# A gated graph network on one core: gates ahead of the next rows' work in the first steps, the fourth group two steps later, the end in halves

## The chip, the cores and the metric

One core of one Trainium2 chip runs the whole program. Times are device microseconds of one execution. The number that counts is the median of several executions; profiles come from one further execution, taken by the hardware profiler.

## The reference, cut to what matters

64 graphs of 128 nodes with 128 features each pass through a normalisation, a ReLU and three layers of a gated graph network; the input is added at the end.

```python
def _gru_cell(inp, h, w_ih, w_hh, b_ih, b_hh):
    gi = inp @ w_ih.T + b_ih
    gh = h @ w_hh.T + b_hh
    i_r, i_z, i_n = jnp.split(gi, 3, axis=-1)
    h_r, h_z, h_n = jnp.split(gh, 3, axis=-1)
    r = jax.nn.sigmoid(i_r + h_r)
    z = jax.nn.sigmoid(i_z + h_z)
    n = jnp.tanh(i_n + r * h_n)
    return (1.0 - z) * n + z * h
A = (adj != 0).astype(x.dtype)
h = jnp.maximum(_layernorm(x, axis=-1), 0.0)
h0 = h
for i in range(3):
    m = jnp.einsum('bnd,de->bne', h, weight[i])
    aggr = jnp.einsum('bst,bsd->btd', A, m)
    h = _gru_cell(aggr, h, w_ih, w_hh, b_ih, b_hh)
return x + h
```

## The kernel before, in words

**Steps.** The 64 graphs are cut into 16 groups of four (512 columns of a tile of 128 partitions). A step is one layer of one group, written (layer, group), and there are 48. The list `order` (lines 34 to 38) says in which order they run: (0,0) (0,1) (0,2) (1,0) (1,1) (0,3) (2,0) (1,2) (2,1), and from the tenth step on in turns (0,i) (1,i-1) (2,i-2). Steps are numbered from 0, so (0,3) is step 5. States are held transposed (features on partitions).

**What a step does.** TensorE turns the group's state back to rows where the layer is above 0 (`transpose4`, line 855), ScalarE copies that to `nat` (505), TensorE multiplies it by the mask of the graph's edges into `ps_g` (903), ScalarE and VectorE split the product into a high and a low part (`g_hi` 523, `g_lo` 697). The state is split in the same way (`h_hi` 569, `h_lo` 399 on GpSimd). Then come 18 matmuls of 512 columns, three for each product of a high and a low part (910, 911, 912): into `ps_hn`, `ps_r`, `ps_in` and `ps_z`. The gates follow: `r` (529, ScalarE), the reset product (706, VectorE), the candidate's input (712, VectorE), tanh (554, ScalarE, result in `ps_n`), `z` (535, ScalarE), the difference h - n (719, VectorE), its product with z (393, GpSimd), and the new state (725, VectorE).

**Slots.** Each engine has its own stream of instructions, written slot by slot by a function `slot(s, it)`. Slot s holds the matmuls of step s, and on the other engines `r`, reset product and tanh of step s and `z`, difference, product and new state of step s-1. On TensorE the order in a slot is: `ps_hn`, an "early" transpose, `ps_r`, the aggregate of the next step, a "late" transpose, `ps_in`, `ps_z`. An aggregate waits for `nat_done`, which stands in ScalarE's stream behind tanh and `z` of the step before. The transpose of (1,g) needs the new state of (0,g).

**The next rows' work.** Groups from 3 on get their first state by way of memory. Each has four stages, placed some slots ahead of the group's first step by `stage_slot` (STATISTICS 8, NORMALISE 6, SQUARES 4, TAKE 2): row statistics and mask (VectorE, with the power -1/2 on GpSimd), the scaled ReLU in two halves of two instructions (489, ScalarE), a transposition of 32x32 squares (686, VectorE) that the queue of SP sends to `bounce` and back in the right places (311, 314), and the split of what came back (517 ScalarE, 406 GpSimd). In a slot these stages stand ahead of the gates on VectorE, and one of the two halves of the ReLU stands ahead of `r` on ScalarE. For group 3 the slots are 1, 2, 3 and 4 (`THIRD`).

**Loop.** Slots 0 to 10 are written out, slots 11 to 28 are three rounds of a loop of six slots, and the rest is written out again (`FIRST`, `PERIOD`, `ROUNDS`). Loads of x and adj for group g+2 are issued by SP once statistics and mask of group g are done.

**The end.** Results of layer 2 leave by 32x32 transposition on VectorE (733), addition of x on GpSimd (420) and four transfers of 64 KB for each group (307), up to group 12. Groups 13 and 14 are turned by TensorE into `ps_t`, VectorE adds x (`late_residual`, 761) and SP stores 256 KB (317). The last step (2,15) is worked in two halves of 256 columns: VectorE's input (739), ScalarE's two tanh (561) and then two `z` (540), VectorE's two differences (747), two products (752), two sums (755), TensorE's transposes (886), the late residual of group 14, and VectorE's two residuals (768). One transfer of 256 KB stores it (365).

## Time and profile before

| | us |
|---|---|
| median of 3 executions | 288.03 |
| lowest, highest | 287.19, 288.27 |
| the profiled execution | 286.88 |
| span of its instructions | 285.1 |
| TensorE busy (share of the span) | 272.2 (95%) |
| VectorE busy | 211.3 (74%) |
| ScalarE busy | 192.6 (68%) |
| GpSimd busy | 154.5 (54%) |

The chain that ended last runs 81% of the span on TensorE and 7% on VectorE. TensorE's granted clock is at full speed in all slices but the last. A share of the span is a mean over three stages that differ: the first 50 us, the middle, and the last 10 us.

### The profile page before, as it was taken

To read this page: it belongs to the slowest core of one execution; us is meant where nothing else is said; L and a number is where in the kernel's file an instruction comes from. 1 tells how busy PE (TensorE), PEld (TensorE's weight loads), DVE (VectorE), ACT (ScalarE), POOL (GpSimd) and SP (SyncE) were. 2 spreads that over 40 slices of the span, in tenths; PEclk is the share of its full clock that TensorE was granted. 3 is DMA by queue.
4 is the path that set the end of the run, shared out by engine and by line. 5 is a ranking of instruction groups with operands and counts; after the bars stand their busy time and mean duration, and the time that the engine had idled before them with its cause. 6 is when DMAs were issued, how large, how long until landed. Compare 5 with 4: busy or idle time off the path is not lost.

```text
span 285.1 us, 5138 instructions
## 1 busy us (share of the span) xinstructions
PE 272.2 (95%) x1437; PEld 227.0 (80%) x1437; DVE 211.3 (74%) x463; ACT 192.6 (68%) x345; POOL 154.5 (54%) x130
## 2 busy tenths in 40 slices
PE   7895998999999999999999999999999999999991
PEld 7683686888888888888888888888888888888880
DVE  3968876695977877886987877788667775665575
ACT  3673885867668686867678686866877747656632
POOL 2533547365274858466464857465745756543530
PEclk9999999999999999999999999999999999999996
DMA  8392051405025163534527163533416064220023
GB/s 214 90 219 79 1 127 57 113 0 140 10 68 121 42 107 110 94 90 96 124 64 156 40 108 113 88 97 84 66 51 98 37 110 80 32 37 2 2 39 109
DMA packets 104740, 23.65 MB, mean 83 GB/s; under 512 B 83984, under 2 KB 103056, under 8 KB 104720
## 3 DMA queue, kind: packets, MB, share of 16 engines
q1 hardware_dynamic: 103920, 23.02, 37.3%
q10 hardware_dynamic: 800, 0.39, 0.5%
q8 instruction: 9, 0.15, 0.2%
q14 instruction: 11, 0.09, 0.1%
HBM read 15.80 MB, written 7.60 MB: 82 GB/s over the span
## 4 chain that ended last, share of the span: by engine, by line
PE 81%; DVE 7%; DMA 3%; issue 3%; ACT 3%; POOL 1%; SPq 1%; DVEq 0%; ACTq 0%; POOLq 0%
PE ps_g L903 14%; PE ps_r L910 7%; PE ps_r L912 7%; PE ps_r L911 7%; PE ps_z L912 7%; PE ps_z L910 7%; PE ps_z L911 7%; PE ps_t L855 5%; PE ps_hn L910 4%; PE ps_in L910 3%; PE ps_hn L912 3%; PE ps_in L911 3%; PE ps_in L912 3%; PE ps_hn L911 3%; DMA x_all<-in_x_dram 1%
## 5 line engine op out<-in xcount | busy, mean ns | idle before, releaser
L393 POOL TENSOR_TENSOR zd<-z,zd 128x512 f32<-128x512 f32 x47 | 60.1, 1279 | 48.4 <-DVE zd L719 48.1
L706 DVE SCALAR_TENSOR_TENSOR rh<-ps_hn,bh,r 128x512 f32<-128x512 f32 x48 | 36.0, 751 | 47.9 <-ACT r L529 43.4
L399 POOL TENSOR_TENSOR h_lo<-h,h_hi 128x512 fp32r<-128x512 f32 x30 | 38.9, 1297 | 44.5 <-ACT h_hi L569 44.5
L554 ACT ACTIVATE ps_n<-rh,bi 128x512 f32<-128x512 f32 x47 | 32.5, 692 | 16.0 <-DVE rh L712 16.0
L569 ACT CAST h_hi<-h 128x512 fp32r<-128x512 f32 x30 | 18.6, 622 | 34.2 <-DVE h L725 34.1
L529 ACT ACTIVATE r<-ps_r,b_rz 128x512 f32<-128x512 f32 x48 | 32.9, 686 | 10.1 <-PE ps_r L912 9.9
L719 DVE TENSOR_TENSOR zd<-h,ps_n 128x512 f32<-128x512 f32 x46 | 31.5, 684 | 10.2 <-ACT ps_n L554 7.7
L903 PEld LDWEIGHTS ps_g<-mask_all,nat 128*128 128x128 f32 x256 | 33.0, 191 | 5.3 <-ACT nat L505 3.1
L903 PE MATMUL ps_g<-mask_all,nat 128*128 128x128 f32 (+1 forms) x256 | 34.2, 276 | 1.0 <-ACT nat L505 1.0
L697 DVE TENSOR_TENSOR g_lo<-ps_g,g_hi 128x512 fp32r<-128x512 f32 x48 | 33.0, 689 | 1.9 <-ACT g_hi L523 1.7
L523 ACT CAST g_hi<-ps_g 128x512 fp32r<-128x512 f32 x48 | 28.1, 585 | 8.2 <-PE ps_g L903 8.2
L712 DVE TENSOR_TENSOR rh<-ps_in,rh 128x512 f32<-128x512 f32 x47 | 32.0, 681 | 0.0
L725 DVE TENSOR_TENSOR h<-ps_n,zd 128x512 f32<-128x512 f32 x45 | 30.7, 682 | 1.4 <-POOL zd L393 1.3
L535 ACT ACTIVATE z<-ps_z,b_rz 128x512 f32<-128x512 f32 x47 | 31.5, 670 | 0.0
L489 ACT ACTIVATE relu_nat<-x_all,minus_mean,rstd 128x128 f32<-128x128 f32 (+1 forms) x52 | 22.8, 491 | 2.4 <-DVE minus_mean L661 1.5
L420 POOL TENSOR_TENSOR x_squares<-h_squares,x_squares 128x512 f32<-128x512 f32 x13 | 16.8, 1296 | 11.7 <-DMA x_squares<-in_x_dram 11.7
L910 PE MATMUL ps_in<-g_hi,v_hi 128*128 128x512 f32 x48 | 22.9, 478 | 0.0
L386 POOL TENSOR_TENSOR rstd<-var_eps,half_power 128x4 f32<-128x4 f32 x16 | 16.5, 1031 | 9.6 <-DVE var_eps L650 9.6
L855 PE MATMUL ps_t<-ident,h 128*128 128x128 f32 x128 | 19.4, 274 | 2.0 <-DVE h L725 2.0
L910 PE MATMUL ps_hn<-h_hi,whh_hi 128*128 128x512 f32 x48 | 19.2, 400 | 1.5 <-DVE h_lo L692 1.5
L910 PE MATMUL ps_r<-h_hi,whh_hi 128*128 128x512 f32 x48 | 19.5, 406 | 0.0
L910 PE MATMUL ps_r<-g_hi,v_hi 128*128 128x512 f32 x48 | 19.0, 396 | 0.0
(117 smaller groups left out, 631.4 us busy)
## 6 DMA issues: line engine op xcount, KB each, us to landing
x_all<-in_x_dram SPq DMA_DIRECT2D x16, 256.0 KB, 3.0
adj_raw<-in_adj_dram SPq DMA_DIRECT2D x16, 256.0 KB, 3.3
x_squares<-in_x_dram SPq DMA_DIRECT2D x52, 64.0 KB, 2.3
bounce<-relu_squares SPq DMA_DIRECT2D x13, 256.0 KB, 2.0
h<-bounce SPq DMA_DIRECT2D x52, 64.0 KB, 2.6
out_dram<-x_squares SPq DMA_DIRECT2D x52, 64.0 KB, 2.0
out_dram<-out_rows SPq DMA_DIRECT2D x2, 256.0 KB, 2.5
out_dram<-relu_nat SPq DMA_DIRECT2D x1, 256.0 KB, 2.6
```

The lines of the kernel that those rows point to most:

```text
L393: pool.tensor_tensor(zd[st.ring][:, :], z_sb[st.ring][:, :], zd[st.ring][:, :], ALU.mult) \
L399: pool.tensor_tensor(h_lo[st.l + 1][st.parity][:, :], state(st.l + 1, st)[:, :], h_hi[st.l + 1][st.parity][:, :].bitcast(f32), ALU.subtract) \
L529: act.activation(r_sb[st.ring][:, :], ps_r[:, :], ACT.Sigmoid, bias=b_rz[:, 0:1]).then_inc(r_done[st.l], 1)
L554: act.activation(ps_n[st.n % 2][:, :], rh[st.ring][:, :], ACT.Tanh, bias=bi[:, 2:3]).then_inc(n_done[st.l], 1)
L697: dve.tensor_tensor(g_lo[st.ring][:, :], ps_g[:, :], g_hi[st.ring][:, :].bitcast(f32), ALU.subtract) \
L706: dve.scalar_tensor_tensor(out=rh[st.ring][:, :], in0=ps_hn[:, :], scalar=bh[:, 2:3], in1=r_sb[st.ring][:, :], op0=ALU.add, op1=ALU.mult). ...
L712: dve.tensor_tensor(rh[st.ring][:, :], ps_in[:, :], rh[st.ring][:, :], ALU.add).then_inc(pre_done[st.l], 1)
L855: ins = pe.transpose(dst[:, b * P:(b + 1) * P], src[:, b * P:(b + 1) * P], ident[:, :])
L903: ins = pe.matmul(ps_g[:, cols], rows[:, cols], mask_all[:, bass.ds(st.g * COLS + b * N, N)], start=True, stop=True)
L910: pe.matmul(ps[:, cols], w_hi[:, rows], a_hi[:, cols], start=start, stop=False)
L911: pe.matmul(ps[:, cols], w_hi[:, rows], a_lo[:, cols], start=False, stop=False)
L912: return pe.matmul(ps[:, cols], w_lo[:, rows], a_hi[:, cols], start=False, stop=stop)
```

## The change

Four things change together.

**Order of steps.** (0,3) and (1,2) change places in the list: the order opens (0,0) (0,1) (0,2) (1,0) (1,1) (1,2) (2,0) (0,3) (2,1). Group 3 takes its state in slot 6 instead of 4. Group 5's NORMALISE moves from slot 6 to 7 and its TAKE from slot 10 to 11. A spare buffer also holds the state (2,2). Slots 0 to 12 are now written out, the loop has two rounds (slots 13 to 24).

**Order in the first slots.** In slots 1 to 3 (on VectorE in slot 8 too) VectorE does difference, statistics, reset product, then shift and squares, then the split of the aggregate, the new state and the candidate's input, and only then mask and aggregated statistics. ScalarE does `r` and the splits ahead of the first half of the ReLU, and tanh ahead of the second. In slots 3 and 6 tanh also goes ahead of `h_hi`. The weights' third part `v_hi[2]`, `v_lo[2]` moves from the head of slot 1 to behind the gates. Group 2's first state is stored behind its aggregate's split.

**End.** Group 13 leaves by VectorE's 32x32 transposition, GpSimd and four transfers, as the groups before it. Group 14 is turned by TensorE, copied by ScalarE, added by GpSimd and stored from ScalarE's queue. In slot 47 the last candidate's input goes ahead of the new state of step 46.

**Last step.** Each half has its own two banks. ScalarE does tanh and `z` of the first half, then of the second, and `z` stays in PSUM, written in place. VectorE does product and sum half by half. The first half is stored from ScalarE's queue, the second from SP's.

```diff
-    order = [(0, 0), (0, 1), (0, 2), (1, 0), (1, 1), (0, 3), (2, 0), (1, 2), (2, 1)]
+    order = [(0, 0), (0, 1), (0, 2), (1, 0), (1, 1), (1, 2), (2, 0), (0, 3), (2, 1)]
-    THIRD = {STATISTICS: 1, NORMALISE: 2, SQUARES: 3, TAKE: 4}
+    FIRST_STAGES = {(3, STATISTICS): 1, (3, NORMALISE): 2, (3, SQUARES): 3, (3, TAKE): 6, (4, STATISTICS): 2,
+                    (5, NORMALISE): 7, (5, TAKE): 11}
-    FIRST = 3 * L + 2
+    FIRST = 4 * L + 1
-        SPARE = [(1, 2), (2, F)]
+        SPARE = [(1, 2), (2, 2), (2, F)]
-        Z_BANKS, OUT_BANKS = [ps_z, ps_g], [ps_hn, ps_in]
+        N_BANKS, Z_BANKS, OUT_BANKS = [ps_n[FINAL.n % 2], ps_r], [ps_z, ps_g], [ps_hn, ps_in]
...
@@ gpsimd @@
+                opening = 1 <= s <= 3
+                if not opening:
+                    for st in first_steps(s, it, STATISTICS):
+                        inverse_deviation(st)
                 for st in leaving(s, it):
                     residual(st)
+                if s == FINAL.n:
+                    residual(Step(s - 2, it))
+                if s == FINAL.n + 1:
+                    late_residual(Step(s - 2, it))
                 for st in gates(s - 1, it):
                     if st.l < L - 1:
                         state_lo(st)
+                if opening:
+                    for st in first_steps(s, it, STATISTICS):
+                        inverse_deviation(st)
...
@@ scalar @@
+            def final_gates(st):
+                free_candidate(st)
                 for k, cols in enumerate(HALVES):
                     act.wait_ge(pre_done[st.l], st.g + 1 + k)
+                    act.activation(N_BANKS[k][:, cols], rh[st.ring][:, cols], ACT.Tanh, bias=bi[:, 2:3]) \
                         .then_inc(n_done[st.l], 1)
+                    act.wait_ge(z_made[st.l], st.g + 1 + k)
+                    act.activation(Z_BANKS[k][:, cols], Z_BANKS[k][:, cols], ACT.Sigmoid, bias=b_rz[:, 1:2]) \
+                        .then_inc(z_done[st.l], 1)
...
-                if s == 1:
-                    v_part_hi(2)
...
+                if s == 1:
+                    take_transposed(EARLY[2])
                 for st in prepared(s, it, "aggregate", "late"):
                     aggregate_hi(st)
+                if s == 1:
+                    first_state(EARLY[2])
+                    v_part_hi(2)
+                if opening:
+                    for st in first_steps(s, it, NORMALISE):
+                        normalise(st, 0)
...
+                behind = [Step(s - 1, it)] if s in (at[(0, 2)] + 1, at[(1, 2)] + 1) else []
                 for st in gates(s - 1, it):
-                    if st.l < L - 1:
+                    if st.l < L - 1 and not behind:
                         state_hi(st)
                 for st in gates(s, it):
...
                         candidate(st)
+                for st in behind:
+                    state_hi(st)
+                if opening:
+                    for st in first_steps(s, it, NORMALISE):
+                        normalise(st, 1)
+                if s == FINAL.n + 1:
+                    late_rows(Step(s - 2, it))
+                if s == FINAL.n + 2:
+                    store_half()
+                    store_late(Step(s - 3, it))
...
@@ vector @@
+                opening = s in (1, 2, 3, at[(0, TURNED)] + 1)
-                if s == 1:
-                    v_part_lo(2)
-                for st in first_steps(s, it, STATISTICS):
-                    row_statistics(st)
-                    mask(st)
-                    aggregate_statistics(st)
-                for st in first_steps(s, it, NORMALISE):
-                    shift(st)
-                for st in first_steps(s, it, SQUARES):
-                    square_rows(st)
+                if not opening:
+                    for st in first_steps(s, it, STATISTICS):
+                        row_statistics(st)
+                    statistics_and_mask()
+                    shift_and_squares()
...
                     if st.n != FINAL.n:
                         difference(st)
+                if opening:
+                    for st in first_steps(s, it, STATISTICS):
+                        row_statistics(st)
                 for st in gates(s, it):
                     reset_product(st)
-                if s == FINAL.n:
-                    late_residual(Step(s - 2, it))
                 first_states_lo("early")
...
+                if opening:
+                    shift_and_squares()
+                if s == 1:
+                    new_state(EARLY[0])
                 for st in prepared(s, it, "aggregate", "late"):
                     aggregate_lo(st)
+                if s == FINAL.n:
+                    final_candidate_input(FINAL)
                 for st in gates(s - 1, it):
+                    if st.n not in (0, FINAL.n):
+                        new_state(st)
+                if s == 1:
+                    v_part_lo(2)
...
+                if s == FINAL.n - 1:
+                    square_state(Step(s - 1, it))
+                if opening:
+                    statistics_and_mask()
```

## Rows read from the trace of the kernel before

**Rows 1.** Stages: us, then busy us and instructions by engine, clock, DMA share, GB/s.

```profile
22.90:51.60 28.70, 24.10 (x123) 18.36 (x121) 22.25 (x50) 19.14 (x36) 15.73 (x13) 1.00 0.26 69
51.60:275.00 223.40, 223.40 (x1188) 188.61 (x1187) 168.03 (x342) 158.43 (x279) 129.67 (x104) 1.00 0.37 77
```

**Rows 2.** Waits of TensorE, whole span: us in total, times, longest us.

```profile
PE ps_t L855 <- DVE h L725: 2.0, 2, 1.4
...
PE ps_g L903 <- ACT nat L505: 1.0, 3, 0.3
```

**Rows 3.** Timeline, opening: start us, us, engine line operation [idle before <-releaser].

```profile
19.04 0.69 ACT L554 ACTIVATE ps_n<-rh,bi 128x512 f32<-128x512 f32 x1 [0.18 <-DVE rh L712]
...
24.85 0.47 PE L910 MATMUL ps_hn<-h_hi,whh_hi 128*128 128x512 f32 x1 [1.54 <-DVE h_lo L692]
...
27.23 0.66 PE L855 MATMUL ps_t<-ident,h 128*128 128x128 f32 x4 [1.45 <-DVE h L725]
...
27.69 0.86 DVE L629 BATCH_NORM_STATS2 stats<-x_all 128x6 f32<-128x128 f32 x4
...
28.47 1.02 DVE L637 TENSOR_SCALAR mask_all<-adj_raw 128x512 f32<-128x512 int32 x1
...
29.41 0.37 DVE L647 BATCH_NORM_AGGREGATE mean_var<-stats 128x2 f32<-128x6 f32 x4
...
41.26 1.05 PE L903 MATMUL ps_g<-mask_all,relu_nat 128*128 128x128 f32 x8
...
41.64 0.62 ACT L517 CAST h_hi<-h 128x512 fp32r<-128x512 f32 x1 [0.30 <-DMA h<-bounce]
...
45.67 0.66 PE L855 MATMUL ps_t<-ident,h 128*128 128x128 f32 x4 [0.54 <-DVE h L725]
```

**Rows 4.** Timeline, the end.

```profile
275.55 0.75 DVE L706 SCALAR_TENSOR_TENSOR rh<-ps_hn,bh,r 128x512 f32<-128x512 f32 x1 [0.55 <-ACT r L529]
...
276.81 0.68 DVE L725 TENSOR_TENSOR h<-ps_n,zd 128x512 f32<-128x512 f32 x1
277.41 0.75 DVE L739 TENSOR_TENSOR rh<-ps_in,rh 128x256 f32<-128x256 f32 x2
277.92 0.87 ACT L561 ACTIVATE ps_n<-rh,bi 128x256 f32<-128x256 f32 x2 [2.46 <-DVE rh L739]
...
279.29 0.79 DVE L752 TENSOR_TENSOR zd<-z,zd 128x256 f32<-128x256 f32 x2
...
280.66 0.68 DVE L761 TENSOR_TENSOR out_rows<-ps_t,x_all 128x512 f32<-128x512 f32 x1
...
282.03 0.37 SPq L365 DMA_DIRECT2D out_dram<-relu_nat  x1
```

**Rows 5.** Timeline, slot 7's first matmul, and ScalarE in slots 8 and 9.

```profile
57.13 0.39 PE L910 MATMUL ps_hn<-h_hi,whh_hi 128*128 128x512 f32 x1
...
67.94 0.69 ACT L554 ACTIVATE ps_n<-rh,bi 128x512 f32<-128x512 f32 x1
68.57 0.67 ACT L535 ACTIVATE z<-ps_z,b_rz 128x512 f32<-128x512 f32 x1
69.14 0.86 ACT L489 ACTIVATE relu_nat<-x_all,minus_mean,rstd 128x128 f32<-128x128 f32 x2
```

**Rows 6.** Costliest groups: xcount, busy us, mean ns, idle before and releaser.

```profile
L393 POOL TENSOR_TENSOR zd<-z,zd 128x512 f32<-128x512 f32 x47 | 60.1, 1279 | 48.4 <-DVE zd L719 48.1
```

**Rows 7.** The chain that ended last: start us, us on the chain, what.

```profile
53.86 0.89 PE ps_g L903 x8
54.75 0.44 PE ps_t L855 x4
```

**Rows 8.** DMA issues: xcount, KB each, median us from issue to landing.

```profile
out_dram<-x_squares SPq DMA_DIRECT2D x52, 64.0 KB, 2.0
out_dram<-out_rows SPq DMA_DIRECT2D x2, 256.0 KB, 2.5
```

**Rows 9.** A wait between 175 and 250 us: us in total, times, longest.

```profile
ACT relu_nat L489 <- issue: 0.9, 1, 0.9
```

More of the change, by code:

```diff
@@ L219, in stage_slot @@
         def stage_slot(g, lead):
-            n = at[(0, g)]
-            if g == TURNED:
-                return THIRD[lead]
-            if lead == STATISTICS:
-                return max(n - lead, THIRD[lead] + 1)
-            return n - lead + (g == F and lead in (SQUARES, TAKE))
+            return FIRST_STAGES.get((g, lead), at[(0, g)] - lead + (g == F and lead in (SQUARES, TAKE)))
         def first_steps(s, it, lead):
@@ L429, in slot @@
                     inverse_deviation(EARLY[2])
-                third = s == at[(0, TURNED)] - 1
-                if third:
-                    transferred_lo(Step(s + 1, it))
+                near = [st for st in first_steps(s, it, TAKE) if st.n == s + 1]
+                for st in near:
+                    transferred_lo(st)
                 for st in gates(s - 1, it):
@@ L600, in slot @@
                     v_part_hi(1)
-                if s <= 1:
+                if s == 0:
                     for st in prepared(s, it, "transpose", "early"):
@@ L610, in slot @@
                     take_transposed(st)
-                for st in first_steps(s, it, NORMALISE):
-                    normalise(st, 1)
+                if not opening:
+                    for st in first_steps(s, it, NORMALISE):
+                        normalise(st, 1)
+                behind = [Step(s - 1, it)] if s in (at[(0, 2)] + 1, at[(1, 2)] + 1) else []
                 for st in gates(s - 1, it):
-                    if st.l < L - 1:
+                    if st.l < L - 1 and not behind:
                         state_hi(st)
@@ L792, in first_states_lo, with statistics_and_mask, shift_and_squares @@
                             first_state_lo(st)
+                def statistics_and_mask():
+                    for st in first_steps(s, it, STATISTICS):
+                        mask(st)
+                        aggregate_statistics(st)
+                def shift_and_squares():
+                    for st in first_steps(s, it, NORMALISE):
+                        shift(st)
+                    for st in first_steps(s, it, SQUARES):
+                        square_rows(st)
+                opening = s in (1, 2, 3, at[(0, TURNED)] + 1)
                 first_states_lo("own")
```

96 lines of the change are left out of this document (42 added, 54 removed).

## The prediction

> **What bounds the kernel now.** I read the stages first [rows 1]. From 51.6 to 275 us TensorE is busy for all 223.40 us: nothing on another engine can shorten that stretch, only make it longer. Before it, from 22.9 to 51.6, TensorE works 24.10 of 28.70 us: 4.6 us of recorded idle time. The waits of TensorE [rows 2] name new states (2.0 in two) and `nat` (1.0 in three). The timeline [rows 3] places them: `ps_hn` of slot 2 at 24.85 waited for group 2's `h_lo`, the transpose of (1,0) at 27.23 and that of (2,0) at 45.67 for new states; the aggregates behind the transposes wait for `nat`. The end [rows 4] is VectorE back to back between two stops at ScalarE.
>
> The profiled execution took 286.88 us, its span 285.1, and the median of the runs is 288.03. The sums below are differences on the span; I carry them to the median unchanged.
>
> **The opening, walked.** The matmuls stay what they are, so the question is where TensorE stands when slot 7 begins: 57.13 before [rows 5]. Both orders have by then done the same work (seven steps, (0,3) against (1,2), five transposes, and the aggregate of step 7). I let each operation start when its engine's predecessor has passed and its releaser ended, with 0.05 us of hand-off. VectorE passes 512 columns every 0.60 us (276.81 to 277.41) [rows 4]; the reset product I take at 0.7, its record less the same overlap. Row statistics are 0.8, a mask 0.94, the aggregation 0.4 and 0.1 for its epsilon (starts 27.69, 28.47, 29.41) [rows 3]. ScalarE: tanh 0.63, `z` 0.57, half a ReLU 0.9 [rows 5]. A GpSimd product is 1.28 [rows 6]. TensorE: 0.89 an aggregate, 0.44 a transpose [rows 7]; from that transpose's end at 55.19 to slot 7 at 57.13 are 1.94 us, and 0.16 by which the chain counts later than the timeline: 2.1 for nine matmuls, 0.7 for three.
>
> Slot 1. tanh(0) at 19.04 is untouched [rows 3]; `z`(0) follows at 19.67, and `r`(1) at 20.24, as `v_hi[2]` no longer stands between. VectorE: difference 19.8, statistics 20.4, reset product 21.2, group 2's `h_lo` 21.95 to 22.6, new state (1,0) 22.5 to 23.2. TensorE is free for `ps_hn`(2) at 23.15 (24.85 less the 1.54 recorded, less 0.16 by which a record's end overhangs the next start): the stall of 1.7 us goes, and the transpose follows at 23.85 instead of 27.23. What is late next is `nat`: split 23.1, `v_lo` 23.7, candidate's input 24.2 to 24.85, tanh 24.9, `z` 25.5, `nat` 26.1 to 26.7. TensorE is done with `ps_r`(2) at 25.65 and waits 1.1 us; the aggregate starts at 26.75, where before even the transpose stood at 27.23.
>
> Slot 2. The mask of group 3 starts at 24.8 beside GpSimd's work on (1,0), so I charge its long form, 1.02 us (28.47) [rows 3]. Difference 26.2, statistics(4) 26.8, reset product 27.6, split 28.5, new state 29.1, input 29.7 to 30.4, tanh 30.45, half a ReLU 31.05, `z` 31.8, `nat`(1,1) 32.4 to 33.0. TensorE finished at 32.3: wait 0.7.
>
> Slot 3. Reset product 33.7, shift and squares 34.4, split 35.15, new state 35.75, input 36.35 to 37.0, tanh 37.1, `h_hi` 37.7, half a ReLU 38.25, `z` 39.05, `nat`(1,2) 39.65 to 40.25. TensorE finished at 38.55: wait 1.75, the largest new one. The aggregate starts at 40.3 against 41.26 [rows 3], with one transpose (0.44) more behind it: a lead of 1.4.
>
> Slots 4 to 6. No ReLU stands ahead of `nat`(2,0): 45.15 to 45.75, TensorE free at 45.85. Before, this stretch lost 0.7 at 45.67, 0.54 recorded and the overhang [rows 3] and 0.5 at the aggregate behind it (one of the three of 0.3 [rows 2], and the overhang). Slot 7 then begins at 54.4: the lead is 2.7. Of the new waits the sum is 3.55 (1.1 + 0.7 + 1.75), of the old ones that plus 2.7, about 6.2.
>
> Slots 7 to 9 give some back. Slot 7 now has a ReLU half (0.9), TAKE of group 4 (0.6) and statistics of group 6: `r`(7) comes about 0.6 late, tanh(7) 0.5. The transpose of (1,3) is now early in slot 9 and its aggregate in the same slot, two slots behind (0,3): `nat` at 13.25 us from the start of slot 7, TensorE free at 12.75. That costs 0.5 to 0.6; the same pattern cost 1.2 around 45.67. I take 0.6, with 0 and 1.3 as ends. From slot 10 on the distances are those of the middle, with no idle time to win. **Opening: 2.7 - 0.6 = 2.1.** Every hand-off can only come later than I let it, so I take 1.8; ends 0 and 3.1.
>
> **DMAs of the moved steps.** Group 3's squares are made at 34.5; SP sends one transfer to `bounce` and four back, before issued from 34.93 with the data taken at 41.64, where ScalarE waited 0.3 on them [rows 3]. Its TAKE is now at about 51, so that the wait goes, and (0,3)'s split has 9 us of room. x and adj of group 5 are issued after group 3's mask (25.8), of group 6 behind the transfer as before: both land long ahead of their statistics. In slots 6 and 11 GpSimd does the TAKE (1.3, as a product) ahead of the product: the new state has that time beside it, at most 0.2 on VectorE, nothing on TensorE. SP's queue passes nothing new.
>
> **The end.** Three parts leave the path. (a) In slot 47 the first late residual (0.60) stood between the reset product at 275.55 and the new state at 276.81, and the new state (0.60) ahead of the last input at 277.41 [rows 4]. The input now follows the reset product, at 276.3, and `ps_in` is there at about 275.9, as slot 47 has one transpose (0.44) less. Tanh of half 0 moves from 277.92 to 276.85; `z` 0 at 277.2, tanh 1 at 277.6, `z` 1 at 278.0 to 278.45 (its matmuls end at 277.3). (b) VectorE: input 276.3 to 277.1, new state 277.05 to 277.7, difference 0 at 277.65, difference 1 at 278.1, product 0 at 278.5, sum 0 at 278.9, product 1 at 279.25, sum 1 at 279.7 to 280.1, against 280.74 before. Half-by-half order costs two dependent hand-offs. (c) The second late residual (0.60, at 280.66) no longer precedes the last residuals. Half 1's transposes are out at 280.65, its residual at 280.7 to 281.1, SP issues at 281.15 instead of 282.03 [rows 4]: 0.9. The last transfer is 128 KB instead of 256. Rows have 2.5 us for 256 KB and 2.0 for 64 [rows 8], so I add 0.1, with 0 and 0.5 as ends. Group 13's square transposition falls into VectorE's idle time of slot 46, its addition behind GpSimd's product at 276.4 to 277.7, its four transfers on SP until 279.8: ahead of SP's last. Group 14: ScalarE's copy at 278.5, GpSimd 279.1 to 280.4, ScalarE's issue behind half 0's at about 281.05, landing at 283.6, level with the last half. Were it later, it would be the end: then (c) is worth 0.3 less. **End: 1.0**, ends 0 and 1.6.
>
> The last product now reads `z` from PSUM. The trace has a half-pair with one PSUM operand at 0.75 us (277.41) and one with none at 0.79 (279.29) [rows 4], so I charge nothing. The Trainium skill (VectorE: DVE Perf Modes, section The TRN2 errata) gives VectorE a fixed 120 cycles with a PSUM source and 58 from SBUF; by that the two products would cost an estimated 0.13 us more and the end would be worth 0.87. The trace does not agree with it for these shapes.
>
> **Sum.** 1.8 + 1.0 = 2.8 us: span 282.3, the profiled execution 284.1, the median 285.2.
>
> **Rivals.**
> - Only the end counts (20%). VectorE's and ScalarE's work per slot is unchanged, so that the stalls only change their names: the walk already turns 6.2 us of waits into 3.55, and 0.6 more in each of slots 2 to 4 behind a late tanh takes the lead away. Against: the first two stalls have a named cause that is gone. Gain 1.0: 287.0.
> - Better than the walk (12%): the mask runs in short form, slot 9 waits for nothing, and the opening gives 3.1. Gain 4.1: 283.9.
> - The end gives nothing (10%): three stores of 512 KB in all meet in its last 3 us, and group 14's lands where the last one did before. Gain 1.8: 286.2.
> - Slower (7%): tanh, half a ReLU, `z` and `nat` in one row on ScalarE become the bound of every opening slot. At slot 3's price of 1.75 in slots 2, 3, 4, 5 and 9 the waits are 8.75 against 6.2, so 2.5 lost, less the end's 1.0: 289.5. It decides from 1.45 us a slot, where 7.2 us of waits use up the end's gain too. For it: the same engine order gave 0.3 to 0.5 before, and now 1.1, 0.7, 1.75. Against: slots 4 and 5 have no ReLU stage.
> - Six more slots are written out (3%). One wait of ScalarE's, 0.9 us, has no releaser and stands in the part written out [rows 9]. One or two more such, not hidden, with the opening at the low end: 288.0. The span of the middle shows that the one there was hidden.
> - The reorder frees nothing since group 3's transfer was the bound: then the 0.3 at 41.64 would be the largest wait. It isn't; no chance of its own.
>
> **Chances.** The forecast has 48%, its own range 284.2 to 286.0. Half a per cent of the time, 1.4 us, is about what a measurement of this kernel can tell from no change. Faster by more: 48 + 12 + 10 = 70%. Within it: the end only and the code, 23%. Slower: 7%. The range takes in all but the slow rival, the code and the outer edges: 283.5 to 287.4.
>
> **What would show it.** `ps_hn` of slot 2 at about 23.2 with no wait; the transpose of (1,0) at about 23.9; waits of TensorE for `nat` of 1.1, 0.7 and 1.75 us near 26.7, 33.0 and 40.3; slot 7's first matmul at 54.4 to 54.8; a wait of about 0.6 before the aggregate of slot 9; full TensorE from there to the end; the two late residuals gone from VectorE and SP's last issue 0.9 us closer to the last `ps_z` matmul chain. It is wrong if `nat` waits beyond slot 5 appear, if slot 7 begins after 56.5, or if a store other than the last half ends the program.

## The result, and the profile after

| | before | after |
|---|---|---|
| median, us | 287.89 (22 runs) | 286.72 (22 runs) |
| lowest, highest | 287.19, 289.5 | 286.21, 288.83 |
| span of the profiled execution | 285.1 | 284.3 |
| median span of the executions | 286.1 (23 runs beside the first experiments) | 284.7 (22 runs) |
| VectorE, ScalarE busy | 211.3, 192.6 | 212.6, 192.2 |

The ratio is 0.9967, with 0.9955 to 0.998 as its interval: 0.95 us faster by the ratio, 1.2 by the medians, where 2.8 was forecast. The time lies in the range (283.5 to 287.4); the forecast of 285.2 is missed, and of the rivals "only the end counts" (287.0) is nearest, in its number and not in its cause: the opening's lead did come, and was lost again in slots 7 to 9.

TensorE's first matmul of slots 2, 7, 8, 9 and 10, timeline of the changed kernel (start us, us, line, operation [idle before <- releaser]), and its waits in between:

```profile
23.36 0.40 PE L958 MATMUL ps_hn<-h_hi,whh_hi 128*128 128x512 f32 x1
...
26.81 1.16 PE L951 MATMUL ps_g<-mask_all,nat 128*128 128x128 f32 x8 [0.75 <-ACT nat L511]
...
33.14 1.16 PE L951 MATMUL ps_g<-mask_all,nat 128*128 128x128 f32 x8 [0.52 <-ACT nat L511]
...
40.13 1.16 PE L951 MATMUL ps_g<-mask_all,nat 128*128 128x128 f32 x8 [1.19 <-ACT nat L511]
...
54.33 0.40 PE L958 MATMUL ps_hn<-h_hi,whh_hi 128*128 128x512 f32 x1
...
60.87 0.47 PE L958 MATMUL ps_hn<-h_hi,whh_hi 128*128 128x512 f32 x1 [1.28 <-DVE rh L745]
...
66.03 0.40 PE L958 MATMUL ps_hn<-h_hi,whh_hi 128*128 128x512 f32 x1
...
67.11 0.66 PE L906 MATMUL ps_t<-ident,h 128*128 128x128 f32 x4 [0.22 <-DVE h L764]
...
69.51 1.16 PE L951 MATMUL ps_g<-mask_all,nat 128*128 128x128 f32 x8 [0.34 <-ACT nat L511]
...
73.04 0.40 PE L958 MATMUL ps_hn<-h_hi,whh_hi 128*128 128x512 f32 x1
```

Down to slot 7 this is the walk: slot 2 at 23.36 without a wait (forecast 23.15; slot 0 itself began at 10.46, 0.22 later than before), the three waits for `nat` at 26.81, 33.14 and 40.13 (forecast 26.75, 33.0 and 40.3), slot 7 at 54.33 (forecast 54.4) against 57.13 [rows 5]. Then 2.8 us of lead are all but used up: slots 7, 8 and 9 take 6.54, 5.16 and 7.01 us, together 18.71. Before they took 5.08, 5.53 and 5.53, together 16.14, for the same matmuls. Slot 10 begins at 73.04, before at 73.27.

Stages of the changed kernel (stretch, us, busy us of PE, PEld, DVE, ACT, POOL, clock, DMA share, GB/s), which answer to [rows 1] with the second stretch cut at slot 10:

```profile
22.90:51.60 28.70, 26.24 (x139) 21.12 (x138) 23.32 (x55) 20.86 (x39) 14.84 (x13) 1.00 0.30 76
51.60:73.04 21.44, 19.60 (x103) 15.75 (x102) 15.21 (x32) 14.16 (x28) 10.85 (x9) 1.00 0.23 58
73.04:275.00 201.96, 201.96 (x1073) 170.45 (x1072) 153.25 (x310) 141.59 (x248) 118.49 (x95) 1.00 0.39 79
```

TensorE works 2.1 us more in the first stretch and has 1.84 us of idle time in the second, where it had none. From slot 10 on it has none in either kernel.

What holds slot 7, on VectorE, ScalarE and GpSimd of the changed kernel:

```profile
55.87 0.41 DVE L676 TENSOR_SCALAR mask_all<-adj_raw 128x512 f32<-128x512 int32 x1
56.19 0.37 DVE L686 BATCH_NORM_AGGREGATE mean_var<-stats 128x2 f32<-128x6 f32 x4
56.59 1.22 DVE L689 TENSOR_SCALAR var_eps<-mean_var 128x4 f32<-128x4 f32 x1
57.72 0.15 DVE L700 SCALAR_TENSOR_TENSOR minus_mean<-mean_var,rstd 128x4 f32<-128x4 f32 x1
...
59.97 0.75 DVE L745 SCALAR_TENSOR_TENSOR rh<-ps_hn,bh,r 128x512 f32<-128x512 f32 x1 [1.50 <-issue]
...
57.91 0.88 ACT L495 ACTIVATE relu_nat<-x_all,minus_mean,rstd 128x128 f32<-128x128 f32 x2 [0.89 <-DVE minus_mean L700]
58.70 0.60 ACT L523 CAST h_hi<-h 128x512 fp32r<-128x512 f32 x1
59.21 0.68 ACT L535 ACTIVATE r<-ps_r,b_rz 128x512 f32<-128x512 f32 x1
...
56.51 1.27 POOL L390 TENSOR_TENSOR h_lo<-h_spare,h_hi 128x512 fp32r<-128x512 f32 x1 [2.67 <-ACT h_hi L588]
```

Read upwards: slot 8's first matmul waits 1.28 us for the reset product of 59.97, which waits for `r` of 59.21, which stands behind half a ReLU. The ReLU waits 0.89 us for the shift (`minus_mean`), which on VectorE stands behind mask, aggregated statistics and the epsilon. The epsilon (the small constant added to the variances; an instruction four columns wide) took 1.22 us instead of 0.17, and ended at 57.81, when GpSimd's low part of a state (56.51 to 57.78) did.

The end, timeline (VectorE, ScalarE and SyncE's queue), to be held against [rows 4], and its stores (xcount, KB, us from issue to landing), against [rows 8]:

```profile
275.33 0.75 DVE L745 SCALAR_TENSOR_TENSOR rh<-ps_hn,bh,r 128x512 f32<-128x512 f32 x1 [0.55 <-ACT r L535]
...
276.71 0.48 ACT L562 ACTIVATE ps_n<-rh,bi 128x256 f32<-128x256 f32 x1 [1.46 <-DVE rh L778]
...
280.35 0.40 ACTq L570 DMA_DIRECT2D out_dram<-relu_nat  x1
280.79 0.48 ACTq L580 DMA_DIRECT2D out_dram<-out_rows  x1
...
280.97 0.40 SPq L355 DMA_DIRECT2D out_dram<-relu_nat  x1
```

```profile
out_dram<-out_rows ACTq DMA_DIRECT2D x1, 256.0 KB, 2.9
...
out_dram<-relu_nat ACTq DMA_DIRECT2D x1, 128.0 KB, 2.0
...
out_dram<-relu_nat SPq DMA_DIRECT2D x1, 128.0 KB, 2.8
```

From the last reset product to SyncE's last issue it is 5.64 us (forecast 5.60; before 282.03 - 275.55 = 6.48), and to the end of the span 8.97 against 9.55. So the instructions gave 0.84 and the landing took 0.26 of it back: the end is worth 0.58.

### The profile page after: what moved, and what is told of

The parts are those of the page before. It is cut to its first block, busy times and chain, and to the rows that moved or that the text cites. A ratio compares the mean times of both kernels' runs of the same rounds, so it can differ in the third digit from the quotient of the medians.

```text
span 284.3 us, 5075 instructions
## 1 busy us (share of the span) xinstructions
PE 271.2 (95%) x1433; PEld 225.8 (79%) x1433; DVE 212.6 (75%) x462; ACT 192.2 (68%) x346; POOL 157.1 (55%) x132
## 4 chain that ended last, share of the span: by engine, by line
PE 70%; DVE 3%; issue 2%; ACT 2%; POOL 1%; ACTq 0%; DVEq 0%; POOLq 0%
PE ps_g L951 12%; PE ps_z L960 6%; PE ps_z L958 6%; PE ps_z L959 6%; PE ps_r L958 6%; PE ps_r L960 6%; PE ps_r L959 6%; PE ps_t L906 4%; PE ps_in L958 3%; PE ps_in L959 3%; PE ps_hn L958 3%; PE ps_in L960 3%; PE ps_hn L960 3%; PE ps_hn L959 3%; DVE h L764 1%
## 5 line engine op out<-in xcount | busy, mean ns | idle before, releaser
L745 DVE SCALAR_TENSOR_TENSOR rh<-ps_hn,bh,r 128x512 f32<-128x512 f32 x48 | 36.0, 750 | 46.8 <-ACT r L535 40.3
L390 POOL TENSOR_TENSOR h_lo<-h,h_hi 128x512 fp32r<-128x512 f32 x29 | 37.5, 1295 | 42.6 <-ACT h_hi L588 42.6
L588 ACT CAST h_hi<-h 128x512 fp32r<-128x512 f32 x29 | 18.0, 622 | 34.3 <-DVE h L764 34.3
L758 DVE TENSOR_TENSOR zd<-h,ps_n 128x512 f32<-128x512 f32 x45 | 30.8, 684 | 9.7 <-ACT ps_n L554 7.2
L764 DVE TENSOR_TENSOR h<-ps_n,zd 128x512 f32<-128x512 f32 x44 | 30.0, 681 | 1.4 <-POOL zd L384 1.4
L411 POOL TENSOR_TENSOR x_squares<-h_squares,x_squares 128x512 f32<-128x512 f32 x14 | 18.1, 1295 | 15.5 <-DMA x_squares<-in_x_dram 15.5
L960 PE MATMUL ps_hn<-h_hi,whh_lo 128*128 128x512 f32 x48 | 19.0, 397 | 0.0
```

What stands on the lines that cost most here:

```text
L390: pool.tensor_tensor(h_lo[st.l + 1][st.parity][:, :], state(st.l + 1, st)[:, :], h_hi[st.l + 1][st.parity][:, :].bitcast(f32), ALU.subtract) \
L745: dve.scalar_tensor_tensor(out=rh[st.ring][:, :], in0=ps_hn[:, :], scalar=bh[:, 2:3], in1=r_sb[st.ring][:, :], op0=ALU.add, op1=ALU.mult). ...
L764: dve.tensor_tensor(state(st.l + 1, st)[:, :], ps_n[st.n % 2][:, :], zd[st.ring][:, :], ALU.add) \
L960: return pe.matmul(ps[:, cols], w_lo[:, rows], a_hi[:, cols], start=False, stop=stop)
```

## The experiments

Medians are of one chip session each; the kernel before, run beside them, had 287.89 (first four), 287.7 (next four), 288.43 (next three) and 288.0 (the twelfth).

**The epsilon in another form.** Its addition (one input, a constant) as an instruction with two inputs from SBUF:

```diff
-                dve.tensor_scalar(var_eps[st.parity][:, :], mean_var[st.parity][:, :, 1], EPS, None, ALU.add) \
+                dve.scalar_tensor_tensor(out=var_eps[st.parity][:, :], in0=half_power[:, :], scalar=-2.0 * EPS,
+                                         in1=mean_var[st.parity][:, :, 1], op0=ALU.mult, op1=ALU.add) \
...
+            dve.wait_ge(power_ready, 1)
```

> The changed kernel, with the epsilon added to the variances by another form of instruction (scalar_tensor_tensor on two inputs in SBUF, as line 700 is, in place of tensor_scalar). In the changed kernel the first matmuls of slots 7 and 10 stand 18.71 us apart, before 16.14 with the same work. Theory A, the wait behind GpSimd: the 4-column tensor_scalar of line 689 took 1.22 us at 56.59 in place of 0.17 as it started while GpSimd worked on 512 columns, and shift, half a ReLU, r and reset product of slot 7 followed it. Then the distance falls by about 1.0 to 17.7, ps_hn of slot 8 waits 0.3 us or less for the reset product (1.28 in the changed kernel), and the kernel is about 1 us faster than the changed one, 0.993 of before. Rival B, the order of the work: shift stands behind row statistics, mask and aggregation, about 2.8 us behind the start of slot 7 whatever the form, and ScalarE's ReLU, TAKE and r follow. Then the distance stays within 0.3 of 18.71 and the time at 0.9967 of before.

Measured: 287.23 us, 0.9977 (0.9962 to 0.9993). VectorE and, below, GpSimd of this run:

```profile
56.31 1.21 DVE L689 SCALAR_TENSOR_TENSOR var_eps<-half_power,mean_var 128x4 f32<-128x4 f32 x1
...
56.23 1.27 POOL L390 TENSOR_TENSOR h_lo<-h_spare,h_hi 128x512 fp32r<-128x512 f32 x1 [2.67 <-ACT h_hi L588]
```

The form is not the cause. Slots 7 to 9 take 18.7 us again, the number of rival B; but the epsilon still lasted until GpSimd's end, so that the wait itself is as theory A describes it.

**Group 5's normalisation back in slot 6**, behind the gates there:

```diff
-                    (5, NORMALISE): 7, (5, TAKE): 11}
+                    (5, TAKE): 11}
-                opening = 1 <= s <= 3
+                opening = s in (1, 2, 3, 6)
...
-                opening = s in (1, 2, 3, at[(0, TURNED)] + 1)
+                opening = s in (1, 2, 3, 6, at[(0, TURNED)] + 1)
```

> The changed kernel, with NORMALISE of group 5 back in slot 6 and there behind the gates on ScalarE and VectorE (shift behind the reset product, the ReLU's halves behind the split and behind tanh). Rival B (in slot 7 r waits for a ReLU that waits for a shift behind the statistics): r of slot 7 starts about 2.9 us after the slot's first matmul instead of 4.9, ps_hn of slot 8 waits for nothing, slots 7 to 9 take 16.7 us instead of 18.71, and the time falls by 1.8 us to 0.990 of before. Theory A alone: the epsilon's 1.22 us stay on VectorE, so the difference of step 6 and the reset product of step 7 stay 1 us late and at least 1.0 of the 2.6 us stays: 17.7 or more, 0.993 or more.

Measured: 285.95 us, 0.9935 (0.9919 to 0.995); slots 7 to 9 18.23 us. The epsilon still took 1.23 (56.93, with GpSimd at 56.85 to 58.13), and the shift, now in slot 6, 1.28 (52.43, with GpSimd at 52.40 to 53.69). The second half of the ReLU still stood ahead of `z`(6) and `r`(7). The 16.7 us of B did not come; the bounds of A held.

**Gates ahead in slot 7 too**, on ScalarE and VectorE:

```diff
-                opening = 1 <= s <= 3
+                opening = s in (1, 2, 3, 7)
...
-                opening = s in (1, 2, 3, at[(0, TURNED)] + 1)
+                opening = s in (1, 2, 3, 7, at[(0, TURNED)] + 1)
```

> The changed kernel, with the gates ahead of the next rows' work in slot 7 too, on ScalarE and VectorE: difference and reset product go ahead of shift, mask and aggregation; r goes ahead of the ReLU's halves. Both theories remove the chain that ends in r here, so both expect ps_hn of slot 8 without a wait. B: what is left is tanh, half a ReLU, z and r of slot 8 in one row: slots 7 to 9 take 17.0 to 17.5, time 0.992. A: the epsilon now stands behind the candidate's input; if GpSimd then works, difference and zd of step 7 are late by 1 us, the transpose of (1,3) in slot 9 waits 1 us or more, and slots 7 to 9 take 17.7 or more.

Measured: 285.49 us, 0.9919 (0.9898 to 0.9941). Slot 7 takes 5.10 us, its old length, slot 8 5.13; the epsilon, now at 61.72, took 0.17. But slot 9 takes 7.64:

```profile
66.43 0.66 PE L906 MATMUL ps_t<-ident,h 128*128 128x128 f32 x4 [0.76 <-DVE h L764]
```

The ReLU's second half had moved between tanh and `z` at 61.73, and `r`(8), reset product and new state of slot 8 came late by it. Of 1.44 won in slot 7, 0.63 were lost there. The total of 17.87 lies where A put it, but not for A's reason, since the epsilon was short here; "gates ahead in slot 7 and two more edits" below moves that half and tests this.

**The end alone**: the kernel before with the new end.

> The kernel before with the changes of the end alone (groups 13 and 14, the last input ahead of the new state, the last step's gates in branches, z in PSUM, two halves stored); order of steps, opening and loop are those of before. If the end is worth what it shows in the changed profile, 0.58 us between the last reset product and the span's end (8.97 against 9.55), the time is 0.998 of before and the opening gives the rest, 0.4 us. If it gives the whole difference (rival: the opening gives nothing, its profile gained 0.43 only by chance), the time is 0.9967 of before. First matmul of slots 7 and 10 at 57.1 and 73.3, give or take 0.3 for the first load.

Measured: 286.85 us, 0.9972 (0.9955 to 0.999), about as fast as the whole change. The 0.58 us that the trace gives the end would be 0.998, which lies within the interval.

**The opening alone**: the kernel before with the new opening.

> The kernel before with the opening of the changed kernel alone: gates first in slots 1 to 3 and behind row TURNED, fourth group two steps later, first rows whole. The end is that of the kernel before. Theory A (the opening's lead of 2.6 us at slot 7 is given back in slots 7 to 9, because slot 7's new order puts the shift of group 5 behind a variance instruction that waits for GpSimd's low part of the state): slots 7 to 9 take 18.7 us again, slot 10 begins within 0.3 us of the kernel before's 73.3, and the median is 287.6 to 288.0, nothing gained. Theory B (the prediction's walk, the loss in the profiled execution of the changed kernel being an accident of it): slots 7 to 9 take 16.1 to 17.4 us and the median is 286.0 to 286.4. The program has six more slots written out, as the changed one: if that costs 0.2 us outside the span, A's median is 287.8 to 288.1.

Measured: 286.86 us, 0.9965 (0.9951 to 0.998). Slots 7 to 9 take 18.71, as A has them, and yet 0.84 us are gained, which A excludes. So the end alone (0.3 to 1.3 us by its interval) and the opening alone (0.6 to 1.4) each measured about as much as both together (0.6 to 1.3). Why the opening gives more than the two traces show came out only with the last four runs.

**The order of steps alone** (old order within the slots, old end), and **the gates alone** (old order of steps):

> Of the opening only the new order of steps and the later stages of groups 3 to 5 are kept (the fourth group two steps later); in slots 1 to 3 every engine keeps the old order, with the next rows' work ahead of the gates; the end is that of the kernel before. By the walk of the prediction the new order alone takes away slot 6's wait for group 3's first state, and the gates alone shorten slots 1 to 3. If both add up (A), slot 7 begins 1.0 to 1.8 us ahead of the kernel before's 57.1, slots 7 to 9 take 18.7 us as in the changed kernel, and slot 10 comes 0.8 to 1.6 us later than the kernel before's: median 288.7 to 289.5. If slots 7 to 9 only take up whatever lead there is, because a transfer or a row of group 5 that doesn't depend on slot 7's start ends last (C), they shorten as slot 7 comes later, slot 10 begins at 73.0 to 73.5 whatever the lead, and the median is 287.6 to 288.1.

> Of the opening only the gates ahead of the next rows' work in slots 1 to 3 and the first rows taken whole are kept; the order of steps, the stages and the end are those of the kernel before. A: the gates are worth 1.0 to 1.6 us by slot 4, and as the old order's slots 7 to 9 have no aggregation with a wait for GpSimd between row statistics and shift, they keep 16.1 to 17.0 us and slot 10 begins 0.5 to 1.5 us earlier than before: median 286.4 to 287.4. C (slots 4 to 9 wait for loads or rows of later groups that come at a fixed time): slot 10 at 73.0 to 73.5, median 287.6 to 288.1. Together with the order alone this tells which part makes the lead and which part loses it.

Measured: 288.28 us, 1.0019 (1.0003 to 1.0035), and 288.41 us, 1.0017 (1.0005 to 1.0029). Both are a little slower than the kernel before, by 0.19 and 0.17%, where the opening as a whole gained 0.35%. The order alone leads by 1.1 at slot 7 (56.01) and loses it and 1.1 more in slots 7 to 9 (18.31): slot 10 is at 74.32, 1.05 behind the kernel before, as A has it. Of the gates alone neither forecast of slot 10 held, but the run shows why they need the new order. ScalarE and TensorE of that run, then two stretches of it:

```profile
42.21 0.62 ACT L522 CAST h_hi<-h 128x512 fp32r<-128x512 f32 x1 [2.92 <-DMA h<-bounce]
...
44.40 0.77 PE L951 MATMUL ps_hn<-h_hi,whh_hi 128*128 128x512 f32 x1 [3.21 <-DVE rh L727]
```

```profile
40.00:44.40 4.40, 1.19 (x7) 0.65 (x5) 0.90 (x2) 1.68 (x3) 1.50 (x2) 0.93 0.57 146
44.40:50.00 5.60, 5.44 (x15) 4.05 (x16) 3.04 (x5) 2.48 (x5) 4.53 (x4) 0.50 0.14 50
```

Slots 1 to 3 are as short as forecast, and then (0,3) waits for its first state, which comes back from memory when it comes. TensorE stood still for 3.21 us, and then ran at a granted clock of 0.50, the 1.2 GHz level, from 44.40 to 50. Slot 7 began at 59.08, 1.95 later than before, and slots 7 to 9 took 16.14. With a span of 287.1 this is one of the long ones of its twelve executions (median 286.65).

**GpSimd's low part late**: the changed kernel with the one instruction of 56.51 moved to the end of slot 7.

```diff
-                    if st.l < L - 1:
+                    if st.l < L - 1 and st.n != at[(1, 2)]:
                         state_lo(st)
...
+                if s == at[(0, TURNED)]:
+                    state_lo(Step(at[(1, 2)], it))
```

> The changed kernel with one instruction moved: GpSimd's low part of the state of row 1, group 2 (its product ran 56.51 to 57.78 in slot 7, beside VectorE's variance instruction of 56.59 that took 1.22 us instead of 0.17) is issued at the end of slot 7. A (VectorE's short instruction on SBUF lasts until GpSimd's operation ends): the variance instruction takes 0.17 to 0.25 us, the shift of group 5 is done by 56.9, half ReLU ends 0.8 to 1.0 us earlier, slots 7 to 9 take 17.7 to 17.9 us instead of 18.7, and the median is 285.8 to 286.0. B (what stretches it has nothing to do with GpSimd, or the next wait takes its place): 1.2 us again or slots 7 to 9 18.5 to 18.8 us, median 286.6 to 286.9.

Measured: 285.75 us, 0.9922 (0.9898 to 0.9945). VectorE and TensorE:

```profile
56.83 0.17 DVE L691 TENSOR_SCALAR var_eps<-mean_var 128x4 f32<-128x4 f32 x1
56.92 0.16 DVE L702 SCALAR_TENSOR_TENSOR minus_mean<-mean_var,rstd 128x4 f32<-128x4 f32 x1
...
60.11 0.47 PE L960 MATMUL ps_hn<-h_hi,whh_hi 128*128 128x512 f32 x1 [0.31 <-DVE rh L747]
```

A holds in each number: 0.17, slots 7 to 9 17.74, median within 285.8 to 286.0 but for 0.05. One GpSimd instruction beside one of VectorE's cost 1 us of slots 7 to 9.

**Both: normalisation in slot 6 and gates ahead in slots 6 and 7.**

> The changed kernel with group 5's normalisation back in slot 6 and the gates ahead of the next rows' work in slots 6 and 7 too, on ScalarE and VectorE. Each edit alone took slots 7 to 9 from 18.7 us to 18.2 and 17.9. A (both remove the same thing, row work ahead of slot 7's gates, and what is left of it is ReLU halves of 0.9 us): slots 7 to 9 take 16.7 to 17.3 us, slot 10 begins 0.6 to 1.2 us ahead of the run with the gates alone, median 284.3 to 284.9. B (the next wait, for the transposed rows of group 3 or the nat rows of group 5 in slot 9, holds slot 10 whatever comes before): slots 7 to 9 take 17.8 us or more, median 285.4 to 285.7.

Measured: 286.03 us, 0.9925 (0.9896 to 0.9954). A fell: slots 7 to 9 take 18.21, no better than the normalisation in slot 6 alone. The second half of its ReLU (56.53 to 57.41) stands ahead of `z`(6) and `r`(7) whatever the other order, and slot 8 waits 0.36 for its reset product. The 17.8 us or more of B hold, but its cause only in part: 0.94 us are left in slot 7 and 1.05 in slot 9, and the median lies above its 285.7.

**A shorter program**: the changed kernel with 12 slots written out and three rounds of the loop. A part of its values aren't the reference's.

> The changed kernel with 12 instead of 13 slots written out ahead of the loop, so that the loop runs three times instead of twice and the program is shorter; the order of every engine's instructions in time is the same. The time outside the span of the profile was 2.05 us in the changed kernel and its variants and 1.8 us in the kernel before, the end alone and the opening alone. If the length of the program makes it, it is 1.8 us here and the median is 286.4 to 286.55; if not, 2.0 to 2.1 us and 286.65 to 286.8. A branch more costs at most 0.1 us, since no engine waits there.

Measured: 286.12 us beside 288.43, 0.9928 (0.9906 to 0.995). Span of the profile 284.3 with slots 7 to 9 at 18.7, as in the changed kernel; time outside the span 1.81 in the median of nine executions, where the changed kernel has 2.04 and the kernel before 1.8. So of the change 0.2 us are paid outside the span, and they went away with the six slots. The opening alone, with 13 slots written out too, has 1.80, so the slots written out do not decide it alone. That length costs only from some point on would fit both, and is not shown.

**The kernel before, again.**

> The kernel before once more, for a second trace of it: its profiled execution had a span of 285.1 us, its other runs a median of 286.0. If the 0.9 us lies in the opening (a load that lands later, so that slots 2 to 6 wait), slot 7 begins at 57.8 to 58.2 in this trace instead of 57.1 and the end is 10.7 to 10.8 us behind the last slot's start again; if it lies in the loop, slots 10 to 47 take longer than 201.1 us. The ratio of the times is 1.000 within 0.002; what it differs by is what such a comparison can't tell.

Measured: 288.08 us, 0.9993 (0.9975 to 1.0012). The trace fell on a short execution again (285.3, median 286.25) and doesn't show where the 0.9 us lie. Slot 7 at 57.28 and the clock down at one place (0.71 from 26 to 28 us, then stretches 28 to 30 and 30 to 32):

```profile
28.00:30.00 2.00, 2.00 (x7) 1.61 (x6) 1.97 (x11) 1.55 (x3) 1.16 (x1) 0.50 0.00 0
30.00:32.00 2.00, 2.00 (x14) 1.76 (x13) 1.03 (x3) 1.86 (x4) 1.21 (x1) 0.94 0.00 0
```

It stood behind the old opening's two stalls (1.52 and 1.45 us at 24.83 and 27.21). Slot 3 began 0.75 later by it, and slot 4 at 39.11, against 39.17 in the other trace: there was slack.

**Gates ahead in slot 7 and two more edits**: the ReLU's second half goes behind slot 8's `r`, and group 14's addition and store go in two halves.

```diff
                 for st in gates(s, it):
                     reset_gate(st)
+                if s == 8:
+                    for st in first_steps(7, it, NORMALISE):
+                        normalise(st, 1)
...
-                if opening:
+                if opening and s != 7:
                     for st in first_steps(s, it, NORMALISE):
                         normalise(st, 1)
...
+            sp.wait_ge(late_out_ready, 1)
+            sp.dma_start(out_v[:, (F - 1) * PER:(F - 1) * PER + PER // 2, :],
```

> The kernel with the gates ahead in slot 7 (slots 7 to 9: 17.87 us, of which slot 9 7.64) with two more edits. First, the second ReLU half of group 5 goes from between tanh and z of slot 7's candidate (61.73 us) to behind slot 8's reset gate. By the walk z is then at 61.73, r at 62.30, the reset product at 63.1 instead of 63.83, the new state at 65.0 to 65.1, TensorE's wait of 0.76 us for it at the transpose of slot 9 falls to 0.1 or less, and the transposed rows are there 0.65 us earlier: slot 9 6.9 to 7.0 us, slots 7 to 9 17.1 to 17.3, slot 10 at most 17.4 behind slot 7. If something else feeds that transpose (rival: the half ReLU only moves the wait to VectorE's transposition of the squares, which then stands ahead of the split), slot 9 stays at 7.5 us or more. Second, group 14's last addition and its store go in two halves, the first issued by SyncE at 279.7 instead of the whole by ScalarE at 280.8. If the end is bound by the 512 KB that share the DMA engines, the last store lands 2.2 to 2.5 us behind its issue instead of 2.8, and from the last slot's start to the end of the span it is 9.8 to 10.0 us instead of 10.15; if it is one store's own latency, it stays at 10.1 to 10.2. Both together: 0.93 to 0.98 us below the run with the gates alone, ratio to the kernel before 0.988 to 0.990; with neither, 0.992.

Measured: 284.31 us beside 288.0, 0.9865 (0.984 to 0.9891): 3.7 us faster than the kernel before and 2.4 faster than the change (medians of two sessions; the two ratios give 2.9). The forecast was 0.988 to 0.990. TensorE at slot 9, SyncE's two last issues, and landing times:

```profile
65.30 0.66 PE L915 MATMUL ps_t<-ident,h 128*128 128x128 f32 x4 [0.19 <-DVE h L773]
...
278.17 0.50 SPq L355 DMA_DIRECT2D out_dram<-out_rows  x1
279.38 0.39 SPq L358 DMA_DIRECT2D out_dram<-relu_nat  x1
```

```profile
out_dram<-relu_nat SPq DMA_DIRECT2D x1, 128.0 KB, 2.3
```

Slots 7 to 9 take 5.08, 5.09 and 6.99 us, together 17.16, as expected: the half ReLU was what slot 9 had waited for. From the last slot's first matmul to the end of the span it is 9.55 us instead of 10.16, less than the 9.8 to 10.0 expected: the last store, which no longer meets 256 KB issued just ahead of it, landed in 2.3 instead of 2.8.

**What varies in the kernel before.** Three more traces of it and one of the changed kernel.

> The kernel before, one more trace. Of its executions about one in two has a mean granted clock of 0.98 to 0.985 and a span of 286.6 to 287.5 us, the others 0.99 and 285.4 to 286.1. Theory K: TensorE's clock falls to the lower level after its stalls of the opening (24.8 and 27.2 us, where the second trace of this kernel shows 0.71, 0.50 and 0.94 in 26 to 32 us), and in the executions of 0.98 it falls a second time, after the stalls at 44 to 46 us, so that slot 7 begins at 58.0 to 58.9 instead of 57.1 to 57.3. Theory S: it falls somewhere in the start (0 to 22 us) or the end, which the change doesn't touch; slot 7 then begins later by what slot 0 or slot 2 already is late.

> The same once more, since a trace falls into either group by chance. K: the stretches with a granted clock under 1 lie between 24 and 52 us. S: before 22 us or after 270 us.

> The same a third time. K: stretches under 1 between 24 and 52 us; S: before 22 us or after 270 us.

> The changed kernel, one more trace. 15 of its 22 executions have a granted clock of 0.992 to 0.997 and a span of 284.3 to 284.9 us, 7 have 0.987 and 285.4 to 285.9. By K its opening has no stall long enough for the clock to fall behind slot 2, so that what falls in the executions of 0.987 falls in the first 14 us, as in the trace of the opening alone (0.77, 0.50, 0.87 from 8 to 14 us, slot 0 0.7 us later and 0.6 longer), and 24 to 52 us is at 1.00 throughout. By S 24 to 52 us is at 1.00 in both kernels.

Measured: 288.11, 288.02, 287.55 and 286.23 us, spans 286.3, 286.2, 285.8 and 284.2. Both theories fell. In the second and third trace the clock is 1.00 in every stretch up to 270 us, which excludes K, and slot 7 is late all the same (58.25, 57.55), by more than slot 0 (10.47, 10.20) or slot 2 is, which excludes S. In the first the clock falls behind the stalls at 25 and 27 us, but not a second time. ScalarE's taking of group 3's first state in these three traces:

```profile
42.84 0.62 ACT L517 CAST h_hi<-h 128x512 fp32r<-128x512 f32 x1 [1.36 <-DMA h<-bounce]
```

```profile
42.78 0.62 ACT L517 CAST h_hi<-h 128x512 fp32r<-128x512 f32 x1 [1.21 <-DMA h<-bounce]
```

```profile
42.07 0.62 ACT L517 CAST h_hi<-h 128x512 fp32r<-128x512 f32 x1 [0.79 <-DMA h<-bounce]
```

With [rows 3] and the other second trace this makes five: taken at 41.64, 41.79, 42.07, 42.78, 42.84, slot 7 at 57.13, 57.28, 57.55, 58.25, 58.31. The distance is 15.47 to 15.49 each time. The load through `bounce`, issued at 37.1 to 37.4, sets the whole rest of the kernel before, and it was taken up to 1.2 us apart, each time after a wait for it (0.30, 0.51, 0.79, 1.21 and 1.36 us). In the changed kernel the same state is taken at 50.63 with no wait; its two traces have slot 7 at 54.33 and 54.02, with slot 0 at 10.46 and 10.14. From slot 0 to slot 10 the five traces of before take 63.03, 63.19, 63.51, 63.92 and 64.16 us, the two of the changed kernel 62.58 and 62.59. From the middle one of the five the opening gains 0.93 us, and the medians of the opening alone gave 0.84.

## Why the prediction was wrong, point by point

- **Slots 1 to 6, lead 2.7: right.** 2.80 measured on the span. The waits for `nat`, recorded 0.75, 0.52 and 1.19 (with 0.16 of overhang 0.91, 0.68 and 1.35), are somewhat below the 1.1, 0.7 and 1.75 of the walk.
- **"Slots 7 to 9 give some back ... I take 0.6, with 0 and 1.3 as ends": this step failed.** It measured 2.57: 1.46 in slot 7, 0.08 in slot 8 (5.08 without a transpose), 1.03 in slot 9. Slot 7's part has two causes. The walk let slot 7's half ReLU start with what stood ahead of it on ScalarE, and did not walk VectorE's list there: the shift that it needs stands behind statistics, mask, aggregation and epsilon, since slot 7 isn't one of the "opening" slots. And the epsilon was priced at 0.1; beside GpSimd's low part of a state it took 1.22. The second cause is shown by moving GpSimd's instruction (1.0 us back in slot 7), the first by moving the gates ahead (1.44 back, both causes together, so 0.46 for the order). Slot 9's wait pattern was forecast at 0.5 to 0.6, and cost 1.03: 0.22 and 0.34 recorded, the rest in the gaps around these stalls and the longer first matmuls behind them. It comes with the new order of steps: slot 9 took 6.99 to 7.04 in every run with that order but the one with a ReLU half in its way (7.64). The 1.02 us of the mask in [rows 3] reads as the same effect in the trace of before: GpSimd worked on a low part from 27.91 to 29.20 us there, and masks with GpSimd idle took 0.41 to 0.43. I took it as a "long form" instead of asking what GpSimd did just then.
- **Opening, 1.8 forecast: 0.23 in the two profiled executions** (slot 10 at 73.04 against 73.27), 0.45 from slot 0 on, and 0.93 from the middle one of the five traces of before.
- **"The reorder frees nothing ... group 3's transfer was the bound": its premise was dismissed wrongly.** One trace had 0.30 of wait there, the smallest of five. The transfer set the time of slot 7 in each of them, and the reorder does free it: the state is taken without a wait. What of this lies beyond the first trace, up to 1.1 us by execution (64.16 less 63.03), was not in the sum. It is why the medians of the opening alone are 0.84 us apart, although the profiled execution of before leaves 0.45.
- **The end, 1.0: sized 0.4 too high.** Its instructions gave 0.84 of the 0.9. The smaller last transfer was to give 0.1 more; it landed 0.26 later instead, in 2.8 us, as three stores of 512 KB in all were issued within 0.62 us. The rival "the end gives nothing" named this meeting; it took 0.26, not all.
- **`z` from PSUM at no charge: right.** The two products took 0.42 (278.32) and 0.41 us (279.11); the pair with `z` in SBUF took 0.79 [rows 4].
- **Middle, slots 10 to 47, no change: right.** 201.10 us from slot 10 to slot 47 after, 201.07 before.
- **The sum was carried to the median unchanged: wrong by two terms of opposite sign**: the kernel before's median span lies 1.0 us above its profiled one, the changed kernel's 0.4, so that 0.6 more was gained than the profiled executions differ by; and 0.2 was lost outside the span.
- **Six more slots written out, 3%:** not as a wait in the opening, but 0.2 us outside the span.

What stays open: the traces give the opening 0.93 us and the end 0.6, together 1.5, and the median spans of the whole change differ by 1.4. The opening alone agrees (0.9 in the span's median); the end alone measured 1.1 there. Its interval takes in 0.6, and the kernel before's spans run from 285.1 to 287.6, so chance may be all of it; this was not separated. Why 0.2 us were lost outside the span is open too. No execution of the kernel before with a granted clock of 0.98 was caught in a trace.

## What to carry to other kernels

Walk the lists of all engines as far as the first slot in which the old and the new order are the same again, not only as far as the stall that the change removes: here 2.8 us of lead were real and 2.6 were lost in the next three slots, 1.5 of them in a slot whose own order had been left as it was. A wait for a DMA of 0.3 us in one trace can be 1.4 in the next; before it is called small, take a second trace, and ask whether everything behind it moves with it. Price an instruction by its longest row too, and look at what the neighbour engine did in that row.

## What the runs showed of the hardware

- **A short VectorE instruction on SBUF can last until an instruction of GpSimd's ends.** Four columns took 1.21 to 1.28 us in six places, four runs (GpSimd's end against VectorE's: 57.78 and 57.81; 57.50 and 57.52; 53.69 and 53.71; 58.13 and 58.16; 39.61 and 39.64; 53.55 and 53.57), 0.85 where it began halfway (31.18 with GpSimd at 30.66 to 32.00), and 0.17 with GpSimd idle. It made no difference whether it had one input from SBUF or two. Row statistics didn't show it: 0.87 at 56.73 beside GpSimd's low part of 56.70, in the run with both edits. The Trainium skill (SBUF — State Buffer, section SBUF: two separate sides) says that VectorE and GpSimd share one pair of ports as an exclusive lock, held for the whole instruction while the other blocks; of VectorE's instructions this holds for those in a 2-port mode or with two inputs from SBUF. The trace agrees, down to four columns.
- **After 3.21 us of idle TensorE the granted clock was 0.50 for 5.6 us**, with 0.84 in the 2 us behind. After two waits of 1.5 us each with three matmuls between them it was 0.50 from 28 to 30 us, and between 0.71 and 0.94 in the 2 us ahead and behind, in two of the five traces of before, and 1.00 throughout in three.
- **A load back from memory was taken 4.4 to 5.4 us after its issue** in five executions of one kernel, each time after a wait for it.
- **A store of 128 KB took 2.0, 2.3 or 2.8 us to land**: 2.8 with 384 KB issued in the 0.62 us ahead of it, 2.3 with 256 KB.
